# Two graph attention layers: the second layer's attention columns made on VectorE and GpSimd, deeper loads, divisions shared with ScalarE

## The edit

The attention columns are computed from W as it lies: a1 and a2 are loaded spread over all partitions, GpSimd multiplies (`attend_w1`), VectorE adds up by heads. The stages `turn_a`, `turn_w1`, `weigh_w1` are gone, and `split_w1` goes in four pieces. The buffers of raw x tiles grow from 4 to 12 (`XR`). ScalarE divides the odd sums of layer 0 (`divide_odd`). `first0` starts on the high parts alone, after 20 instead of 16 warm-up transposes. In the finish only the last unit is split between two paths (tiles 2 and 3 first), before it was the last two; the early statistics take half of the row, and VectorE normalizes two tiles. All five lists of `ORDER` are new.

```diff
-    XR = 4
+    XR = 12
...
+            def attend_w1(_, i):                      # gpsimd
+                v, half = divmod(i, 2)
+                if i == 0:
+                    pool.wait_ge(w1_loaded, 16 * KC)
+                    pool.wait_ge(a12_loaded, 32)
+                if i - 1 > 0:
+                    pool.wait_ge(wa_done, i - 1)
+                ks = slice(2 * half, 2 * half + 2)
+                pool.tensor_tensor(w1_att[:, ks, :], w1_raw[:, ks, :], a12[:, v, :].unsqueeze(1).broadcast_to([P, 2, D]), ALU.mult
+                                   ).then_inc(w1_att_ready, 1)
...
+            def attend_w1(_, i):                      # vector
+                v, half = divmod(i, 2)
+                ks = slice(2 * half, 2 * half + 2)
+                dve.wait_ge(w1_att_ready, i + 1)
+                dve.tensor_reduce(a_cols[:, ks, v, :], w1_att[:, ks, :].rearrange("p k (h o) -> p k h o", h=H), AX.X, ALU.add
+                                  ).then_inc(wa_done, 1)
...
+            def divide_odd(b, k):                     # scalar
+                g, c = k
+                s = (2 * b + g) * T + c
+                act.wait_ge(rden0_ready, s + 1)
+                for q in range(Q):
+                    ins = act.activation(hp[b][:, g * Q + q, c, :], ps_sum[s % 3][:, q * C:q * C + d], ACT.Copy,
+                                         scale=rden0[s % 3][:, q:q + 1])
+                ins.then_inc(hp_ready[1], 1)
...
             def mask(b, u):
                 dve.wait_ge(adj_loaded[m % RING], 16 * (m // RING + 1))
+                if b > 0:
+                    dve.wait_ge(xT_lo_ready, XR)
...
-            for _ in range(16):
+            for _ in range(20):
                 pe.transpose(ps_xt[:, 0, :], ident[:, :], ident[:, :])
             def first0(_, __):
                 for n, k in ((0, 0), (1, 0), (0, 1), (0, 2), (0, 3), (1, 1), (1, 2), (1, 3)):
+                    pe.wait_ge(w0_hi_ready, k + 1)
+                    if k == 0:
+                        pe.wait_ge(xT_hi_ready, n + 1)
+                    pe.matmul(y, hi[:, k, :], w0_hi[:, k, :], start=(k == 0), stop=False)
                     pe.wait_ge(w0_ready, k + 1)
                     if k == 0:
                         pe.wait_ge(xT_lo_ready, n + 1)
...
-            def turn_a(_, __):
...
-            def turn_w1(_, q):
...
-            def weigh_w1(_, k):
...
             def sum0(b, k):
-                if s - 2 > 0:
-                    pe.wait_ge(hp_ready, s - 2)
+                if s >= 3:
+                    pe.wait_ge(hp_ready[(s - 3) % 2], (s - 3) // 2 + 1)
...
-            return 2 if m >= B * U - 2 else TH
+            return 2 if m == B * U - 1 else TH
...
-                dve.wait_ge(res_ready, b * U + U - 2)
-                dve.bn_stats(stats_last[:, t - TH, 0, :], x_res[:, slot(b, t), 0:(H - 2) * d]).then_inc(most_ready, 1)
+                dve.wait_ge(res_ready, b * U + U // 2)
+                dve.bn_stats(stats_last[:, t - TH, 0, :], x_res[:, slot(b, t), 0:Q * d]).then_inc(most_ready, 1)
...
-        "norm_last": [(1, 7)],
+        "norm_last": [(1, 5), (1, 7)],
...
-        "first0 project0*3 turn_w1*2 project0 turn_w1*2 turn_a project0*4 weigh_w1 project0 turn_top0 weigh_w1 "
-        "spread_top0 project0 weigh_w1 project0 weigh_w1 project0*2 sum0*2 project0 sum0*5 turn_top0 sum0 spread_top0 "
-        "sum0*22 split_x1 sum0*2 split_x1*2 project1 split_x1 project1 split_x1 project1*2 split_x1*2 project1*2 split_x1 "
+        "first0 project0*8 turn_top0 project0 spread_top0 project0*5 sum0*10 turn_top0 spread_top0 sum0*22 split_x1*2 "
+        "project1 split_x1*2 project1*2 split_x1*2 project1*2 split_x1*2 project1*3 split_x1 turn_top1 spread_top1 "
```

More of the change, by code:

```diff
@@ L21 @@
     "tensor": (
[14 rows of a table removed]
-    "scalar": (
-        "load_w0 split_x*2 load_w0*3 split_x leaky load_adj split_x pick split_x load_adj leaky split_x leaky split_w1 "
-        "turn_w1*2 split_x*2 load_adj leaky*2 load_adj leaky*2 split_x*2 load_adj turn_w1*2 split_x leaky load_adj*2 "
-        "split_x load_adj split_x spread_top0 load_adj weigh0 leaky split_x leaky weigh0*2 split_x low_w1 weigh0 leaky*2 "
[18 rows of a table removed]
-    "vector": (
-        "load_w0 split_x*2 load_w0*3 split_x*4 score*2 split_w1 split_x mask split_x mask score*2 split_x mask split_x "
-        "mask score turn_a score split_x mask score*2 top0 mask split_x turn_top0 split_x spread_top0 mask weigh0 mask "
[13 rows of a table removed]
-    "gpsimd": (
[8 rows of a table removed]
[13 rows of a table added]
+    "scalar": (
+        "load_w0 split_x load_adj split_x load_adj load_w0*3 split_x*2 leaky*2 split_x pick leaky split_x leaky split_x "
+        "leaky split_x leaky*2 load_adj split_w1 split_x leaky split_w1 load_adj split_w1*2 split_x*4 spread_top0 "
+        "load_adj*2 leaky split_x leaky weigh0*2 load_adj low_w1 load_adj split_x leaky split_x weigh0*2 leaky load_adj*3 "
+        "weigh0*2 divide_odd load_adj weigh0*2 leaky divide_odd leaky*3 load_adj divide_odd load_adj divide_odd elu*3 "
+        "load_adj elu spread_top0 divide_odd weigh0 load_adj weigh0 norm0 divide_odd norm0 weigh0*2 divide_odd*2 elu*2 "
+        "weigh0*2 norm0*2 divide_odd elu divide_odd elu weigh0*2 divide_odd norm0*2 divide_odd elu norm0*2 divide_odd elu "
[17 rows of a table added]
+    "vector": (
+        "load_w0 split_x*2 load_w0*3 split_x*2 score split_x score split_x score*2 split_x mask split_x score mask score "
+        "split_w1 split_x score*2 split_x top0 attend_w1 split_x attend_w1 split_x attend_w1 turn_top0 mask spread_top0 "
+        "mask split_x attend_w1 mask split_x weigh0 mask weigh0 split_x split_w1 split_x split_w1 mask*2 weigh0*2 mask "
[13 rows of a table added]
+    "gpsimd": (
[8 rows of a table added]
     "sync": (
-        "load_w0 load_xt*2 load_w0*3 load_xt*4 load_w1 load_xt*10 load_rows*4 store_x1*4 load_rows*4 store_x1*4 "
-        "load_rows*4 load_x1*8 store_x1*4 load_rows*4 store_x1*4 load_x1*6 load_residual*2 load_x1*2 load_residual*2 "
-        "store1*4 load_residual*4 store1*12 "),
[4 rows of a table added]
 }
@@ L107, in streams @@
         "leaky": tiles,
+        "attend_w1": [(0, k) for k in range(KC)],
         "weigh0": tiles,
@@ L120, in streams @@
         "load_adj": tiles,
-        "split_w1": [(0, 0)],
         "pick": [(0, 0)],
-        "turn_w1": [(0, k) for k in range(KC)],
+        "split_w1": [(0, k) for k in range(KC)],
         "spread_top0": batches,
         "low_w1": [(0, 0)],
+        "divide_odd": [(0, (0, 1)), (0, (0, 3)), (0, (0, 5)), (0, (0, 7)), (0, (1, 1)), (0, (1, 3)), (0, (1, 5)), (0, (1, 7)), (1, (0, 1)), (1, (0, 3)), (1, (0, 5)), (1, (0, 7)), (1, (1, 1)), (1, (1, 3)), (1, (1, 5)), (1, (1, 7))],
         "norm0": tiles,
@@ L130, in streams @@
         "all1": [(b, k) for b in range(B) for k in range(2 * U)],
-        "evict1": [(0, (0, 0)), (0, (0, 1)), (0, (0, 2)), (0, (0, 3)), (0, (1, 0)), (0, (1, 1)), (0, (1, 2)), (0, (1, 3)), (0, (2, 0)), (0, (2, 1)), (0, (2, 2)), (0, (2, 3)), (0, (3, 0)), (0, (3, 1)), (0, (3, 2)), (0, (3, 3)), (0, (4, 0)), (0, (4, 1)), (0, (4, 2)), (0, (4, 3)), (0, (5, 0)), (0, (5, 1)), (0, (5, 2)), (0, (5, 3)), (0, (6, 0)), (0, (6, 1)), (0, (6, 2)), (0, (6, 3)), (0, (7, 0)), (0, (7, 1)), (0, (7, 2)), (0, (7, 3)), (0, (8, 0)), (0, (8, 1)), (0, (8, 2)), (0, (8, 3)), (0, (9, 0)), (0, (9, 1)), (0, (9, 2)), (0, (9, 3)), (0, (10, 0)), (0, (10, 1)), (0, (10, 2)), (0, (10, 3)), (0, (11, 0)), (0, (11, 1)), (0, (11, 2)), (0, (11, 3)), (0, (12, 0)), (0, (12, 1)), (0, (12, 2)), (0, (12, 3)), (0, (13, 0)), (0, (13, 1)), (0, (13, 2)), (0, (13, 3)), (0, (14, 0)), (0, (14, 1)), (0, (14, 2)), (0, (14, 3)), (0, (15, 0)), (0, (15, 1)), (0, (15, 2)), (0, (15, 3)), (1, (0, 0)), (1, (0, 1)), (1, (0, 2)), (1, (0, 3)), (1, (1, 0)), (1, (1, 1)), (1, (1, 2)), (1, (1, 3)), (1, (2, 0)), (1, (2, 1)), (1, (2, 2)), (1, (2, 3)), (1, (3, 0)), (1, (3, 1)), (1, (3, 2)), (1, (3, 3)), (1, (4, 0)), (1, (4, 1)), (1, (4, 2)), (1, (4, 3)), (1, (5, 0)), (1, (5, 1)), (1, (5, 2)), (1, (5, 3)), (1, (6, 0)), (1, (6, 1)), (1, (6, 2)), (1, (6, 3)), (1, (7, 0)), (1, (7, 1)), (1, (7, 2)), (1, (7, 3)), (1, (8, 0)), (1, (8, 1)), (1, (8, 2)), (1, (8, 3)), (1, (9, 0)), (1, (9, 1)), (1, (9, 2)), (1, (9, 3)), (1, (10, 0)), (1, (10, 1)), (1, (10, 2)), (1, (10, 3)), (1, (11, 0)), (1, (11, 1)), (1, (11, 2)), (1, (11, 3)), (1, (12, 0)), (1, (12, 1)), (1, (12, 2)), (1, (12, 3)), (1, (13, 0)), (1, (13, 1)), (1, (13, 2)), (1, (13, 3)), (1, (14, 0)), (1, (14, 1)), (1, (15, 0)), (1, (15, 1))],
@@ new lines, in streams @@
```

(167 more changed lines are left out.)

## The computation

```python
# x: (16, 1024, 512) f32, adj: (16, 1024, 1024), H = 8 heads of d = 64
def layer0(h, adj, W_r, a):                      # the other weight cancels in the softmax
    Wh_r = leaky_relu((h @ W_r).reshape(B, H, N, d), 0.2)
    e = Wh_l @ a + swapaxes(Wh_r @ a, 2, 3)
    att = softmax(where(adj > 0, e, -9e15), -1)
    return elu((att @ Wh_r).reshape(B, N, H * d))
def layer1(x, adj, W, a1, a2):
    h = einsum('bnf,hfo->bhno', x, W)
    s1, s2 = einsum('bhno,ho->bhn', h, a1), einsum('bhno,ho->bhn', h, a2)
    e = leaky_relu(s1[..., :, None] + s2[..., None, :], 0.2)
    attn = softmax(where(adj > 0, e, -9e15), -1)
    return transpose(einsum('bhnm,bhmo->bhno', attn, h))
x = layernorm(x + layer0(x, adj, W_r, a))
x = layernorm(x + layer1(x, adj, W, a1, a2))
```

## Baseline

| | before |
|---|---|
| median of the runs, us | 391.71 |
| profiled execution, time / span of its slowest core, us | 390.96 / 389.0 |
| spans of the eight cores, us | 384.8 to 389.0 |
| granted TensorE clock, mean of a core | 0.980 to 0.992 |
| busy: TensorE, VectorE, ScalarE, GpSimd | 95%, 78%, 67%, 68% |
| chain that ended last, by engine | TensorE 90%, DMA 3%, VectorE 2%, GpSimd 1%, ScalarE 1% |
| DMA moved in the first eight of 40 slices | 170 to 222 GB/s |

### Its profile

One profiled execution on the slowest core, in us unless ns is written; L12 is line 12 of the kernel. 1 busy time (PEld: TensorE's weight loads), 2 busy tenths in 40 slices (PEclk: granted clock), 3 DMA queues, 4 the chain that ended last, 5 costly groups with the idle time before them and its releaser, 6 DMA issues.

```text
span 389.0 us, 7903 instructions; the slowest of 8 cores (384.8 to 389.0 us)
## 1 busy us (share of the span) xinstructions
PE 371.5 (95%) x2816; PEld 357.0 (92%) x2816; DVE 304.3 (78%) x586; ACT 261.5 (67%) x737; POOL 264.9 (68%) x270
## 2 busy tenths in 40 slices
PE   5999999999999999999999999999999999999980
PEld 4788788999999998999999999999999999999970
DVE  2266679988868752257799898999999999989984
ACT  4365254065572764676558788789998979877994
POOL 2424377577826265544549889989999999979683
PEclk9999999999999999999999999999999999999995
DMA  7879858613469816152000000000000510100114
GB/s 188 196 215 217 202 172 222 170 49 111 106 186 246 215 58 186 32 121 44 0 3 2 1 2 3 0 2 3 1 2 27 144 49 0 57 0 3 55 55 162
DMA packets 19898, 34.09 MB, mean 88 GB/s; under 512 B 6034, under 2 KB 6034, under 8 KB 19860
## 3 DMA queue, kind: packets, MB, share of 16 engines
q1 hardware_dynamic: 17556, 25.21, 24.3%
q10 hardware_dynamic: 2304, 8.39, 7.7%
HBM read 25.20 MB, written 8.39 MB: 86 GB/s over the span
## 4 chain that ended last, share of the span: by engine, by line
PE 90%; DMA 3%; DVE 2%; POOL 1%; ACT 1%; issue 1%; SPq 0%; POOLq 0%; ACTq 0%; DVEq 0%
PE ps_ax L1261 16%; PE ps_four L1285 16%; PE ps_y L1285 15%; PE ps_y L1188 11%; PE ps_ax L1188 5%; PE ps_four L1136 3%; PE ps_four L1137 2%; PE ps_four L1138 2%; PE ps_y L1220 2%; PE ps_y L1219 2%; PE ps_y L1218 2%; PE ps_y L1212 2%; PE ps_y L1214 2%; PE ps_y L1213 2%; PE ps_four L1244 2%; DMA hh<-adjT 2%
## 5 line engine op out<-in xcount | busy, mean ns | idle before, releaser
L1034 DVE SCALAR_TENSOR_TENSOR gate<-ps_four,fac,at 128x512 fp32r<-128x512 f32 x256 | 171.6, 741 | 10.2 <-PE ps_y L1285 8.3
L1261 PE MATMUL ps_ax<-xs,at 128*128 128x260 f32 x512 | 73.5, 286 | 0.0
L1285 PE MATMUL ps_four<-xs,gate 128*128 128x260 f32 x512 | 69.1, 283 | 0.0
L1261 PEld LDWEIGHTS ps_ax<-xs,at 128*128 128x128 f32 x512 | 66.9, 188 | 1.5 <-issue 0.4
L1285 PE MATMUL ps_y<-xs,gate 128*128 128x260 f32 x496 | 66.4, 282 | 0.0
L1285 PEld LDWEIGHTS ps_four<-xs,gate 128*128 128x128 f32 x512 | 65.1, 188 | 0.6 <-DVE gate L1034 0.2
L1285 PEld LDWEIGHTS ps_y<-xs,gate 128*128 128x128 f32 x496 | 62.6, 188 | 0.2
L819 ACT ACTIVATE ax<-ps_ax,fac 128x130 f32<-128x130 f32 x128 | 40.4, 372 | 21.0 <-PE ps_ax L1261 20.8
L620 POOL TENSOR_TENSOR xs<-xw,xs 128x1040 fp32r<-128x1040 f32 x16 | 35.9, 2244 | 16.7 <-ACT xs L804 16.7
L634 POOL TENSOR_TENSOR ev<-ev 128x520 f32<-128x520 f32 (+1 forms) x32 | 34.8, 1088 | 10.4 <-ACT ev L840 10.3
L637 POOL TENSOR_TENSOR ev<-ev,ax 128x520 f32<-128x520 f32 (+1 forms) x32 | 37.9, 1186 | 5.4 <-ACT ax L819 1.2
(11 more groups left out here) (175 smaller groups left out, 829.1 us busy)
## 6 DMA issues: line engine op xcount, KB each, us to landing
hh<-adjT ACTq DMA_DIRECT2D x16, 512.0 KB, 5.4
x_res<-x_scratch SPq DMA_DIRECT2D x24, 256.0 KB, 5.7
hh<-xT SPq DMA_DIRECT2D x16, 256.0 KB, 6.6
x_res<-x SPq DMA_DIRECT2D x16, 256.0 KB, 5.1
x_scratch<-x_res SPq DMA_DIRECT2D x16, 256.0 KB, 2.2
...
```

What stands on the lines that cost most here:

```text
L1034: ins = dve.scalar_tensor_tensor(out=gate[m % 2][:, u, :], in0=ps_b[m % 2], scalar=fac[b][:, 0, u, h:h + 1], in1=at32[:, u, half * NH:(hal ...
L1261: mm = pe.matmul(ps_ax[:, 0:4 * C], at32[:, u, c * P:(c + 1) * P], xs[:, s:s + 2, u, 2:4, :].rearrange("p s a c -> p s (a c)"), start=(u = ...
L1285: mm = pe.matmul(gated_sum(M)[:, 0:4 * C], gate[m % 2][:, u, i * P:(i + 1) * P], xs[:, (b * H + h) % Q, u, :, :].rearrange("p a c -> p (a ...
```

## A guess before measuring

The prediction took TensorE, busy 95% of the span, to set the time; 5.28 us of removed work plus 0.70 us of earlier start made some 6.0 us, so 391.7 - 6.0 = 385.7, given as 386.0 us, range 382.5 to 390.5.

## Timing with the edit

Run time went up by 1.2%.

The changed kernel takes 395.05 us (median; 394.89 to 396.7, 4 runs) against 391.15 us beside it: a ratio of 1.0116, 95% interval 1.0079 to 1.0154. It is slower by about 1.2%, where a gain of 1.5% was forecast.

The account below looks back on a forecast made before the run.

Parts of the forecast that it names:

- The sum: Over TensorE's list and its first matmul: 5.28 us of removed work plus 0.70 us of earlier start, some 6.0 us saved.
- 5.28 us for the transposes and products: TensorE's list: 16 transposes of W (1.74 us), four of a1 and a2 (0.34), their products (3.20) go.
- 0.70 us for an earlier first matmul: TensorE's start: first matmul no longer waits for the low part of the weights, whose last piece took VectorE 0.70 us.
- neither GpSimd's products nor ScalarE's divisions should reach TensorE: Added work, GpSimd 9 us before the first batch's weighting, ScalarE 22 us in a half-idle stage, should not delay TensorE.
- 9 us estimated: GpSimd multiplying W by a1 and a2 in four pieces, priced from 2.24 us for 1,040 elements.
- strongest way to no gain: Adjacency tiles (about 6 us each) or ScalarE's divisions stall TensorE, plus hand-over loss: 393 us; within 0.5% 0.12, slower 0.08.

## Review

### Why the prediction was wrong

**Main cause.** The kernel got slower mainly because the attention columns, taken off TensorE, were put on GpSimd and VectorE in the very stage in which VectorE prepares the x tiles for TensorE. GpSimd's four products take 10.8 us in one go. With these products cut to 16 elements a partition (the columns are left out), and VectorE's own sums left in full, the kernel took 391.63 us instead of 395.05, its ratio to the kernel before fell from 1.0116 to 1.0053, and the mean span of the cores over all executions from 390.9 to 387.2 us. That is 3.4 of the 9.0 us between the forecast of 386.0 us and the measurement, the largest single part; the others follow below.

**What was taken off TensorE.** The sum took 5.28 us for the transposes and products that TensorE no longer does, and 0.70 us for an earlier first matmul. The instructions did go. But on the mean core the sums of layer 0 ended at 124.8 us, against 125.0 before, while TensorE's waits on the way there grew from 2.1 to 8.0 us and its loss to the lower clock stayed at 1.3 us. With the start, these waits and this loss taken off, TensorE's own work fell from 115.6 to 109.8 us, an estimate from the unrounded means: 5.8 us. So the size of this term was about right, and waits used it up. The 0.70 us was read from a row that does not stand ahead of the first matmul. That row, a low part of the weights on VectorE, begins at 9.14 us; on the same core the first matmul began at 6.10 us and had waited for the low part of an x tile:

```profile
6.10 0.47 PE L1123 MATMUL ps_four<-w,xT_hi 128*128 128x512 f32 x1 [0.94 <-DVE xT_lo L874]
```

On the mean core the first matmul began 0.24 us earlier after the change.

**The step that failed** is the sentence that neither GpSimd's products nor ScalarE's divisions should reach TensorE, since TensorE had five projections to run while GpSimd caught up. For GpSimd, it priced the time well (9 us estimated, 10.8 us measured), and counted only when GpSimd itself would be free again. VectorE stands between the two, and it moves at GpSimd's pace in two ways.

- *Instruction by instruction.* VectorE's subtraction of two SBUF tensors took 0.68 us alone and 2.06, 1.63 and 1.74 us beside the products. With the products cut to 256 elements each it took 1.10, 0.78 and 0.77 us; with them gone, 0.69. The Trainium skill, "SBUF — State Buffer", section "SBUF: two separate sides", says that GpSimd and VectorE instructions with two SBUF inputs take their shared ports as an exclusive lock for a whole instruction; the trace agrees, as the wait shrinks with the length of the GpSimd instruction and VectorE's reductions of one tensor kept their 1.2 us.
- *By the order of its list.* VectorE sums up each product in its fixed list, between the x tiles and the maximum that `spread_top0` on TensorE waits for; TensorE idled 1.94 us there. In the changed kernel the holds alone already kept VectorE back until each product was done. With each product cut into four pieces the holds were short, and VectorE stood idle 1.2 to 1.3 us for each product instead. GpSimd then took 13.0 us, TensorE's wait became 3.52 us, and the kernel took 396.38 us.

With the products cut short, TensorE's waits ahead of the sums were 3.2 us on the mean core instead of 6.1.

After the second wait the clock of TensorE fell on half of the cores. From 44 to 50 us, after that idle time, the granted clock of TensorE was 0.72 on the slowest core: a part of the stretch ran at the lower of its two levels, 1.2 instead of 2.4 GHz. It was 1.00 with the products cut short, and 1.00 before the change. First the windows view of the changed kernel, then of the one with the products cut short (core 7 of both):

```profile
44.00:50.00 6.00, 5.41 (x18) 4.34 (x19) 4.47 (x6) 1.33 (x3) 4.28 (x4) 0.72 0.64 137
```

```profile
44.00:50.00 6.00, 6.00 (x27) 4.51 (x26) 5.52 (x7) 3.04 (x6) 4.09 (x4) 1.00 0.59 184
```

The columns are the busy time (and instructions) of TensorE, its weight loads, VectorE, ScalarE and GpSimd, then the granted clock, the DMA share and GB/s: 18 matmuls instead of 27 in these 6 us. A share of 0.72 of full speed loses 6 x 0.28 = 1.7 us of work. Against the kernel before this is no extra loss on the mean core: there three cores ran at the lower level from about 8 to 15 us, and up to the sums it cost 1.3 us on the mean core, as after the change.

**ScalarE's divisions reached TensorE too.** The prediction's strongest way to no gain named late adjacency tiles, ScalarE's late divisions and a little more lost at the hand-over to the second layer, and gave 393 us. The direction came true, and so did a part of the cause. In the sums TensorE waits 0.55 us on every core for a quotient of ScalarE. At the hand-over the first projection of layer 1 waits for all quotients, and the last one is now ScalarE's: the projection comes 2.15 us behind the last sum on every core, 0.78 before, when it did not wait. On seven of the eight cores ScalarE's quotient ended this wait, as the list of TensorE's waits shows for core 1 (total us, times, longest):

```profile
PE ps_y L1211 <- ACT hp L727: 1.3, 1, 1.3
```

But giving the divisions back is no remedy: with all of them on VectorE again the kernel took 397.33 us, 2 us more, since VectorE's masks then came later and the hand-over took 2.6 us. Late loads play a smaller part. At most four x tiles in flight gave 395.18 us, no change. Two adjacency tiles issued later, on top of the short products, gave 390.62 against 391.63 us, with overlapping intervals.

**What the forecast left out behind that.** It let everything after the first stage stay as it was. In the trace after, TensorE waits 1.9 us in the sums instead of 0.1: 0.7 us for a mask and 0.65 us for a maximum, both from VectorE, and the 0.55 us for ScalarE. The hand-over costs 1.4 us more, the stretch from there to the last matmul is 1.1 us longer, and the finish takes 11.9 instead of 11.6 us, in stretches where TensorE has the same matmuls as before. With the products cut short the waits in the sums and the hand-over stay as they are, and 0.7 and 0.4 us are lost behind them, which is part of why the kernel without its main fault still is no faster than before the change. Apart from the divisions, which of the changed parts or entries of the lists causes these losses was not tried.

**Uneven cores.** The time is that of the slowest core. Over all executions its span lay 1.6 us above the mean span before and 2.7 us above it after, so 1.1 us of the loss come from less even cores. In the profiled execution after, the four cores that ended late (391.8 to 393.1 us) are those whose fourth x tile landed last, at 16.5 to 17.9 us; on the others it landed at 14.4 to 15.6 us, and it was issued at 4.4 to 4.5 us on all. What makes these loads slower on one core of a pair (0 and 1, 2 and 3, and so on) is left open; neither the run with four x tiles in flight nor the one with later adjacency tiles ended it.
